# Attention with the third turned piece ahead of the next head's exponentials, first key weights and one output tile moved

**Trace summary.** How to read it: one execution, slowest core, us unless ns; L and a number is a source line. 1 busy time by engine, 2 the same in 40 slices (tenths; PEclk the granted TensorE clock), 3 DMA queues, 4 the chain that set the end, 5 groups by cost and what they waited for, 6 DMA issues and landing times.

```text
span 2960.4 us, 61447 instructions
## 1 busy us (share of the span) xinstructions
PE 2886.5 (98%) x22062; PEld 2498.2 (84%) x22062; DVE 2098.2 (71%) x4129; ACT 1377.3 (47%) x2546; POOL 1933.7 (65%) x2046
## 2 busy tenths in 40 slices
PE   7999999999999999999999899999999999999998
PEld 6888888888789999999998688888888888888786
DVE  4676666766687777777777677777777777776756
ACT  3454444544422222222221576776777766776322
POOL 7777777777777777777775666666666666664000
PEclk9999999999999999999999999999999999999999
DMA  3111111111233333323231111111111111111111
GB/s 99 40 43 27 24 39 45 25 24 24 57 78 101 86 86 89 83 83 83 80 84 57 40 47 43 50 43 53 46 43 50 43 51 46 45 48 31 43 53 36
DMA packets 173373, 160.05 MB, mean 54 GB/s; under 512 B 52928, under 2 KB 137024, under 8 KB 173216
## 3 DMA queue, kind: packets, MB, share of 16 engines
q1 hardware_dynamic: 117552, 91.11, 10.4%
q10 hardware_dynamic: 15696, 57.15, 5.6%
q0 software_dynamic: 39968, 9.57, 4.1%
HBM read 151.04 MB, written 6.68 MB: 53 GB/s over the span
## 4 chain that ended last, share of the span: by engine, by line
PE 92%; DVE 5%; ACT 1%; issue 1%; DMA 0%; POOL 0%; DVEq 0%; SPq 0%; ACTq 0%
PE bank L448 24%; PE bank L450 23%; PE bank L449 23%; PE bank L1036 18%; PE bank L610 2%; DVE bf_code L1279 1%; PE bank L1647 1%; DVE acc L1231 1%; DVE plain_code L1334 1%; DVE stats L262 0%; DVE x_lo L252 0%; ACT plain_a L679 0%; DVE acc L275 0%; DMA acc<-in_x_dram 0%; PE bank L1020 0%
## 5 line engine op out<-in xcount | busy, mean ns | idle before, releaser
L848 POOL DMA_INDIRECT gathered_rows<-in_codebook_dram,codes_at x1224 | 1217.8, 995 | 374.9 <-issue 372.7
L1036 PEld LDWEIGHTS bank<-bf_code 128*128 128x128 bf16 x10656 | 596.2, 98 | 15.7 <-issue 9.9
L1036 PE MATMUL bank<-bf_code 128*128 128x128 bf16 x10656 | 605.2, 219 | 2.4 <-DVE bf_code L1279 2.4
L2223 POOL TENSOR_TENSOR rounded_c<-plain_c,rounded_c 128x256 fp32r<-128x256 f32 x448 | 373.7, 863 | 221.2 <-ACT rounded_c L1818 221.2
L448 PE MATMUL bank<-rounded_c 128*128 128x512 f32 (+3 forms) x1152 | 424.1, 368 | 7.4 <-ACT plain_c L1830 5.2
L450 PE MATMUL bank<-rounded_c 128*128 128x512 f32 (+3 forms) x1152 | 416.9, 362 | 0.0
L449 PE MATMUL bank<-rounded_c 128*128 128x512 f32 (+3 forms) x1152 | 415.6, 361 | 0.0
L448 PE MATMUL bank<-rounded_a 128*128 128x512 f32 (+3 forms) x768 | 275.8, 359 | 10.7 <-DVE rounded_a L783 8.2
L1172 ACT ACTIVATE fp_code<-plain_code,row_shift 128x1024 f16<-128x1024 int32 x111 | 127.3, 1147 | 337.4 <-DVE bf_code L1279 290.6
L448 PEld LDWEIGHTS bank<-rounded_c 128*128 128x128 f32 x1152 | 217.5, 189 | 73.0 <-ACT plain_c L1830 32.0
L450 PE MATMUL bank<-rounded_a 128*128 128x512 f32 (+3 forms) x768 | 268.3, 349 | 0.0
(11 more groups left out here) (170 smaller groups left out, 5909.6 us busy)
## 6 DMA issues: line engine op xcount, KB each, us to landing
plain_code<-in_picked_rows_dram ACTq DMA_DIRECT2D x109, 512.0 KB
plain_c<-in_qkv_w_dram SPq DMA_DIRECT2D x96, 256.0 KB, 3.0
gathered_rows<-in_codebook_dram,codes_at POOLq DMA_INDIRECT x1224
plain_a<-in_w_q_dram SPq DMA_DIRECT2D x8, 1024.0 KB, 5.3
plain_a<-in_w_o_dram SPq DMA_DIRECT2D x8, 1024.0 KB, 5.5
plain_c<-in_gate_w_dram SPq DMA_DIRECT2D x32, 256.0 KB, 3.1
plain_c<-in_decay_dram SPq DMA_DIRECT2D x32, 256.0 KB, 2.6
plain_c<-in_out_w_dram SPq DMA_DIRECT2D x32, 256.0 KB, 2.5
```

What stands on the lines that cost most here:

```text
L848: e.indirect_dma_start(gathered_rows[0:m, t % 2, k, c * CODE:(c + 1) * CODE], None, codebook, bass.IndirectOffsetOnAxis(ap=codes_at[0:m, t ...
L1036: op = e.matmul(banks[G_BANK + q % PICK_RING][:, g * P:(g + 1) * P], row_hot[:, q // 2 % 2, b, at:at + P], part[:, b, :], start=(b == 0 an ...
L2223: op = e.tensor_tensor(cw_lo[g][:, w, :, :].rearrange("p c n -> p (c n)"), src(g)[:, i * HALF_K * P:(i + 1) * HALF_K * P], cw_hi[g][:, w, ...
```

**Old kernel.**

| what | value |
|---|---|
| time, median of three runs | 2954.39 us |
| the profiled execution: its own time, and its span | 2962.58 us, 2960.4 us |
| TensorE (PE) busy | 2886.5 us, 98% |
| VectorE (DVE), ScalarE (ACT), GpSimd (POOL) busy | 2098.2, 1377.3, 1933.7 us |
| chain of waits that ended last | PE 92%, DVE 5%, ACT 1%, issue 1% |
| PE busy in 120 to 350 and 350 to 580 us | 230.00 us of each 230 |
| PE waits for a turned piece's low part (L783), 0 to 700 us | 6.9 us in 3 waits |
| PE waits for probabilities (L774), 700 to 820 us | 2.2 us in 1 wait |

**Task.**

```python
def _L0_attn_ref(hidden_states, w_q, w_k, w_v, w_o):       # (2, 512, 512), 32 heads, 8 key heads of 128
    q = (hidden_states @ w_q).reshape(B, S, Hkv, g, D)
    k = (hidden_states @ w_k).reshape(B, S, Hkv, D)
    v = (hidden_states @ w_v).reshape(B, S, Hkv, D)
    scores = jnp.einsum('bqhgd,bkhd->bhgqk', q, k) * scale
    scores = jnp.where(causal, scores, -jnp.inf)
    probs = jax.nn.softmax(scores.astype(jnp.float32), axis=-1).astype(q.dtype)
    attn = jnp.einsum('bhgqk,bkhd->bqhgd', probs, v)
    return attn.reshape(B, S, Hq * D) @ w_o
x = _layernorm(x + _L0_attn_ref(x, ...), axis=-1)
# then an MLP whose weights are codebook[idx], a linear attention, and an MLP of integer weights
```

**Modification.** In heads 1 to 7 the item `T(s-1, 2)` goes ahead of `E(s)` on every engine, where before only head 7 had it so; in the others it stood behind `PV(s-1, 0)`. In the last group the tile `O(0, 2)` goes from head 6 to the end of head 7. The first key weights are split after the first four tiles of x instead of after all eight, and the first key products wait for four tiles of x each instead of all eight at once. The load of the later tiles' gather indices goes behind the first weight loads.

```diff
+    if last:
+        fills[6] = [("O", 0, 1)]
     for s in range(8):
         f = fills[s]
+        turn_first = s > 0
         plan.append(("S", s))
         if s:
             plan += [("T", s - 1, 0), ("T", s - 1, 1)]
         plan += f[:1]
-        if s == 7:
+        if turn_first:
             plan.append(("T", s - 1, 2))
         plan.append(("E", s))
         plan += mid[s]
         if s:
             plan.append(("PV", s - 1, 0))
-            if s < 7:
+            if not turn_first:
                 plan.append(("T", s - 1, 2))
             plan.append(("PV", s - 1, 1))
         plan.append(("N", s))
...
         plan += f[2:]
+        if last and s == 7:
+            plan.append(("O", 0, 2))
         plan += end[s]
...
                     for i in halves[0]:
                         low(i)
+                    early["first lows"](e)
...
                     if turn and not (half and split_turns):
                         highs(e, half)
+                    if not normalise and half == 0:
+                        early["first highs"](e)
...
             e.dma_start(acc[:], x.rearrange("(t p) d -> p t d", p=P)).then_inc(x_loaded, 16)
-            if "B" in phases:
-                e.dma_start(codes_at[:, 1:FT, :, :].bitcast(I32), idx[:, 1:FT, :, :]).then_inc(idx_loaded, 16)
...
                 for k in "kvqo":
                     load(k, 0)
+                if "B" in phases:
+                    e.dma_start(codes_at[:, 1:FT, :, :].bitcast(I32), idx[:, 1:FT, :, :]).then_inc(idx_loaded, 16)
...
+                            if k == "K" and first:
+                                e.wait_ge(x0_ready, (item[1] + 1) * TILES // 2)
...
-                e.wait_ge(x0_ready, TILES)
                 groups(e, run)
...
+            early["first highs"] = lambda e: a_weights_high(e, "k", 0, 0)
...
-                for k in "kqv":
+                for k in "qv":
                     for part in range(W_PARTS[k]):
-                        prep(k, 0, part)
+                        a_weights_high(e, k, 0, part)
...
+            early["first lows"] = lambda e: a_weights_low(e, "k", 0, 0)
...
-                for k in "kqv":
+                for k in "qv":
                     for part in range(W_PARTS[k]):
-                        prep(k, 0, part)
+                        a_weights_low(e, k, 0, part)
```

More of the change, by code:

```diff
@@ L629, in run, with a_weights_high @@
                                 m.then_inc(pv_made, 1)
-                e.wait_ge(x0_ready, TILES)
                 groups(e, run)
                 run(KV_HEADS, False, False, True)
-            def a_scalar(e):
[L636 to L648, removed]
+            def a_weights_high(e, k, g, part):
+                e.wait_ge(w_loaded[k], (g + 1) * 16)
+                if not (isinstance(g, int) and g == 0):
+                    if k == "k":
+                        e.wait_ge(unit_made, cnt.base(g - 1, "unit") + 2)
+                    if k == "v":
+                        e.wait_ge(unit_made, cnt.base(g - 1, "unit") + 5)
+                    if k == "q":
+                        e.wait_ge(unit_made, cnt.base(g, "unit") - 4)
+                    if k == "o":
+                        e.wait_ge(unit_made, cnt.base(g, "unit") + 15)
+                e.activation(w_part(w_hi[k], k, part), w_part(stage[k], k, part), ACT.Copy
+                             ).then_inc(w_hi_done[k], 1)
+            early["first highs"] = lambda e: a_weights_high(e, "k", 0, 0)
+            def a_scalar(e):
                 def run(g, first, last, tail=False):
@@ L702, in run, with a_weights_low @@
                         elif k == "W":
-                            prep(item[1], g if item[1] == "o" else g + 1, item[2])
-                for k in "kqv":
+                            a_weights_high(e, item[1], g if item[1] == "o" else g + 1, item[2])
+                for k in "qv":
                     for part in range(W_PARTS[k]):
-                        prep(k, 0, part)
+                        a_weights_high(e, k, 0, part)
                 groups(e, run)
                 run(KV_HEADS, False, False, True)
+            def a_weights_low(e, k, g, part):
+                e.wait_ge(w_hi_done[k], g * W_PARTS[k] + part + 1)
+                e.tensor_tensor(w_part(w_lo[k], k, part), w_part(stage[k], k, part),
+                                w_part(w_hi[k], k, part).bitcast(F32), ALU.subtract).then_inc(w_ready[k], 1)
+            early["first lows"] = lambda e: a_weights_low(e, "k", 0, 0)
             def a_vector(e):
[L712 to L715, removed]
                 def run(g, first, last, tail=False):
@@ L792, in run @@
                         elif k == "W":
-                            prep(item[1], g if item[1] == "o" else g + 1, item[2])
+                            a_weights_low(e, item[1], g if item[1] == "o" else g + 1, item[2])
                 e.wait_ge(consts_ready, 1)
-                for k in "kqv":
+                for k in "qv":
                     for part in range(W_PARTS[k]):
-                        prep(k, 0, part)
+                        a_weights_low(e, k, 0, part)
                 groups(e, run)
```

**Outcome.** The kernel needs nearly the same time, 0.43% less.

| what | before | after |
|---|---|---|
| median of seven runs, us | 2955.35 | 2944.18 |
| lowest to highest, us | 2953.71 to 2960.14 | 2940.87 to 2946.95 |
| ratio, 95% interval | | 0.9957 [0.9948, 0.9966] |
| the profiled execution: its own time, span, us | 2962.58, 2960.4 | 2943.58, 2941.4 |

The kernel is 11.2 us faster, within the range given. The two profiled executions lie 19.0 us apart by their spans, since that of before is 7.2 us above its kernel's median. What belongs to the change has to be taken from the traces stretch by stretch.

The account below looks back on a forecast made before the run. The prediction took TensorE to bound the kernel: start 2.5, first group 4.2 plus about 4 of clock, end 1.3, together about 12 us, cut by the gathers' slack to 8.4 us, giving 2946.0 us, range 2940.5 to 2951.5 us.

Parts of the forecast that it names:

- The start wins 2.5 us: First key product: its 2.45 us wait for the weight's low part, behind eight tiles of x, goes; about 2.5 us won.
- The first group wins 4.2 us of waits and 4 us of clock: First group of heads: three 2.3 us waits at the last value product shortened, 1.4 us each; about 4 us of clock back.
- The moved tile wins 1.3 us: End of attention: output tile fills the 2.19 us wait for the last head's probabilities; its old place may wait 0.9 us.
- TensorE has 8.8 us of slack to the gathers, and what is won beyond it becomes a wait with a slower clock behind: Next layer's gathered rows: last gather lands 2.9 us after 1600.5 us, turned at 1612.23; slack 8.8 us, gain 8.4 us.
- buys nothing: Later groups, 90 to 780 us: TensorE's busy time fills every window, so moving the third turned piece there gains nothing.
- The other side, exponentials pushed back in every later head, 17 us: Some 49 later heads: exponentials 0.5 us later make turns wait about 0.35 us each; 2963 us; chance of slower 0.05.
- its last step: At the gathered rows: of together about 12 us won by the end of attention, 8.4 us survives, giving 2946.0 us.

**Why the prediction was right in the time and wrong in one step.**

The main cause: the change wins about 13.7 us of TensorE's time by the end of the first group of heads, by ending three waits of 2.3 us there, the half clock that followed them, and a wait at the start; and it keeps most of them (the kernel is 11.2 us faster) because the same reordering, in the seven later groups, lets GpSimd finish its gathers of codebook rows for the next layer 8 us earlier (last issue at 1592.5 instead of 1600.5 us). With the later groups left in their old order the kernel took 2957.67 us against 2959.3 for the kernel before on the same chip (ratio 0.9993, no gain that can be told), as TensorE stood 10.7 us for the gathers; with eight gathers left out besides, it took 2946.61 us (0.9956), the gain of the whole change (0.9957).

- *The start wins 2.5 us.* Right in kind, a little small: 3.2 us by the first head, and in eight traces this head's turned pieces begin at 40.05 to 40.88 us with the start changed, at 43.45 to 44.35 us without. No run changed the start alone. The wait of 2.45 us is gone, and so is a half-clock stretch behind it (granted clock 0.67 from 18 to 21 us before), which had not been counted.
- *The first group wins 4.2 us of waits and 4 us of clock.* Both were too small. From the first to the seventh head TensorE stood idle for 6.9 us before and 1.3 us after, so 5.6 us of waits went; the stretch got 10.5 us shorter, which leaves 4.9 us for the clock. That the clock is a cost of its own was seen by filling the waits with nine idle matmuls each: the waits stayed, the clock didn't fall, and the stretch from the first to the seventh head took 62.3 us instead of 68.4. By the time of the whole kernel that run was not told apart from the one before (0.9993 [0.9983, 1.0003]), so this rests on one trace.
- *The moved tile wins 1.3 us.* In the trace the wait of 2.2 us went, 0.3 us came where the tile had been and 0.4 us at the last head's third piece: 1.5 us. With the tile alone put back, the last group with the rest of attention took 1.2 us longer in the trace. In the times it could not be told: that kernel's ratio was 0.9964 [0.9952, 0.9977], the whole change's 0.9957 [0.9948, 0.9966].
- *TensorE has 8.8 us of slack to the gathers, and what is won beyond it becomes a wait with a slower clock behind.* The mechanism was there with the later groups left in their old order: the last gather was issued at 1603.8 us, TensorE stood 10.7 us for it, and the clock was at half for some 5 us of work behind. In the change itself no such wait occurred. The step that failed stands at the head of the prediction: that moving the piece in the later groups "buys nothing". It buys TensorE nothing (alone: 1.0004 [0.9994, 1.0014]; in the traces the six groups behind the first even take 0.6 to 0.8 us longer with it), but it was taken to leave the row of gathers where it was, and the last gather moved from 1600.5 to 1592.5 us. In the three traces with the later groups reordered the last gather is issued between 1591.9 and 1592.8 us, in the four full ones without between 1598.4 and 1603.8 us.
- *The other side, exponentials pushed back in every later head, 17 us.* No such wait is in the trace after; TensorE was busy in all of 100 to 700 us.

The forecast of 2946.0 us was 1.8 us from the 2944.18 us measured, but the time doesn't bear out its last step. The 8.4 us of gain were what the slack of 8.8 us would let through of 12 us; the change itself lifted that cap, and the 12 us without it would have given 2942.4 us, just as near and in the same range. That the win in attention was also taken too small (12 us instead of 13.7 us at the start and in the first group alone, and more than 1 us for the tile) had no part in the forecast, since the cap cut it off. That the number is so close is luck.

Why the gathers get shorter is shown in part. In attention, in all eight traces, each gather of over 1.6 us lies across two of VectorE's subtractions for the weights' low parts; here one gather of the kernel before, of 1.94 us against a median of 0.947, with two such subtractions:

```profile
367.00 1.28 DVE L714 TENSOR_TENSOR rounded_a<-plain_a,rounded_a 128x512 fp32r<-128x512 f32 x2
367.16 1.94 POOL L848 DMA_INDIRECT gathered_rows<-in_codebook_dram,codes_at  x1 [0.30 <-issue]
```

Counted from 100 to 760 us, nine gathers before took over 1.6 us, three after, and fifteen with the whole change but the later groups in their old order. At 0.95 us more than the median each, as an estimate, six fewer are 5.7 us of the 8 us, and twelve fewer 11.4 us where the last issue lies 11.3 us apart (1603.8 against 1592.5 us). The subtraction reads both its inputs from SBUF. The Trainium skill ("GPSIMD Engine Reference", section "Key points") says that GpSimd shares its SBUF interfaces with VectorE and that VectorE instructions with two SBUF inputs contend there; the trace agrees, with these 1.94 us. No run moved the subtractions alone, so that they are the cause is argued and not shown, and why the new order makes the two meet less often was not tried.

**What to carry to other kernels.**

Before a gain on the busiest engine is booked, look for the other engine that runs an unbroken row of its own through the same stretch, and read how long before its use that row ends: here the slack was 8.8 us, and whether that row ended at 1592.5 or at 1603.8 us decided between 11 us of gain and nothing. Then ask whether the edit also changes how fast that row runs, since a reordering that leaves the busiest engine's time alone can still move its neighbours. And where a run's time agrees with a theory, look into the trace before believing it: reordering the first group alone made the kernel about 5 us faster, as if only the ended waits counted, while the trace showed the group's full gain made, clock and all, and part of it given back 1500 us later.

**What the runs showed of the hardware.**

Waits of 2.3 us on TensorE, three within 30 us, were each followed by a stretch at 1.2 GHz instead of 2.4 (granted clock 0.50), and the slower matmuls cost 4.9 to 6.1 us beside the 6.9 us of the waits. Three windows of the kernel before, one behind each wait:

```profile
54.00:56.00 2.00, 2.00 (x8) 1.62 (x8) 0.91 (x5) 0.00 (x0) 1.59 (x2) 0.50 0.07 4
66.00:70.00 4.00, 4.00 (x16) 3.60 (x16) 2.28 (x10) 0.64 (x2) 2.87 (x4) 0.50 0.08 3
78.00:80.00 2.00, 2.00 (x10) 2.00 (x10) 1.32 (x4) 1.63 (x3) 1.48 (x2) 0.50 0.04 2
```

The same waits filled with matmuls that nobody reads left the clock at 1.00. The Trainium skill ("TensorE: Matmul & The Clock Gate", section "What's actually happening") has the half clock as the default that activity releases; the filled waits agree. One wait of this length doesn't always bring the clock down: one and the same wait of 2.2 us in a later layer was followed by full clock in the execution of before (1.00 from 1665 to 1673 us) and by half clock in that of after (0.50 from 1652 to 1654 us). During the 10.7 us wait for the gathers the clock fell, and over 14 us of that wait and the work behind it the mean was 0.52.
